# Second layer's feed-forward: rounding with an added and subtracted multiple of the grid step, and ACT in place of DVE for one copy

## What was changed

`fp4_round` divides by the scale as before. Then it takes the power of two of each quotient by masking its bits, raises that to at least 1, multiplies it by 1.5 x 2^22, adds the result to the quotient and takes it away again. This takes the place of seven comparisons with the midpoints, and of the steps that set the sign aside and put it back. The same function rounds the weights, the inputs and the products. In `ffn` the ring of PSUM banks no longer makes an exception for a single group: group 0, the only one of this layer, is copied by ACT. The other layers' feed-forwards have more groups, and their copies are assigned as before.

```diff
-    link(v.tensor_tensor(blk(a), blk(src), wide(rc), ALU.mult))
-    link(v.tensor_scalar(a.bitcast(U32), a.bitcast(U32), 0x7FFFFFFF, None, ALU.bitwise_and))
-
-    link(v.tensor_scalar(q, a, 5.0, 2.0, ALU.is_gt, ALU.mult))
-    for mid in (3.5, 2.5):
-        link(v.scalar_tensor_tensor(out=q, in0=a, scalar=mid, in1=q, op0=ALU.is_gt, op1=ALU.add))
-    link(v.tensor_scalar(q, q, 2.0, None, ALU.mult))
-    for mid in (1.75, 1.25, 0.75, 0.25):
-        link(v.scalar_tensor_tensor(out=q, in0=a, scalar=mid, in1=q, op0=ALU.is_gt, op1=ALU.add))
-    link(v.tensor_scalar(sc, sc, 0.5, None, ALU.mult))
-
-    link(v.scalar_tensor_tensor(out=q.bitcast(I32), in0=src.bitcast(I32), scalar=-2 ** 31, in1=q.bitcast(I32),
-                                op0=ALU.bitwise_and, op1=ALU.bitwise_or))
-    link(v.tensor_tensor(blk(out), blk(q), wide(sc), ALU.mult))
+    link(v.scalar_tensor_tensor(out=blk(a), in0=blk(src), scalar=1.0 - 2.0 ** -24, in1=wide(rc),
+                                op0=ALU.mult, op1=ALU.mult))
+    link(v.tensor_scalar(q.bitcast(U32), a.bitcast(U32), 0x7F800000, None, ALU.bitwise_and))
+    link(v.tensor_scalar(q, q, 1.0, 1.5 * 2.0 ** 22, ALU.max, ALU.mult))
+    link(v.tensor_tensor(a, a, q, ALU.add))
+    link(v.tensor_tensor(a, a, q, ALU.subtract))
+    link(v.tensor_tensor(blk(out), blk(a), wide(sc), ALU.mult))
...
-    ring = Ring([(k, "v" if len(groups) == 1 or k % 2 else "a") for k in range(len(groups))])
-    NQ = 16
+    ring = Ring([(k, "v" if k % 2 else "a") for k in range(len(groups))])
+    NQ = 9
```

## What the kernel has to compute

```python
BLOCK = 16
_GRID = jnp.array([0.0, 0.5, 1.0, 1.5, 2.0, 3.0, 4.0, 6.0])
_MID = jnp.array([0.25, 0.75, 1.25, 1.75, 2.5, 3.5, 5.0])
def fp4_quant_dequant(x):
    ...
    scale = jnp.max(jnp.abs(xb), axis=-1, keepdims=True) / 6.0
    scale = jnp.maximum(scale, jnp.float32(1e-12))
    xn = xb / scale
    idx = jnp.searchsorted(_MID, jnp.abs(xn))
    q = _GRID[idx] * jnp.sign(xn) * scale
...
gate = fp4_linear(x, w_gate)      # 128 -> 352
y = fp4_linear(x, w_up)           # 128 -> 352
h = silu(gate) * y
return fp4_linear(h, w_down)      # 352 -> 128
...
x = x + jnp.tanh(g_ffn[1]) * _L1_ffn_ref(_layernorm(x, axis=-1), ...)
```

## The kernel as it stood

| | before |
|---|---|
| time, median of 3 runs | 2495.47 us (2491.81 to 2497.37) |
| the profiled execution's own time | 2502.14 us |
| its span in the trace | 2500.4 us |
| PE, DVE, ACT, POOL busy | 1964.8, 1644.9, 1217.3, 917.0 us |
| mean granted clock of PE | 0.877 of full speed |
| 1417 to 1590 us, the stage of the change: PE, DVE, ACT busy | 41.7, 114.9, 9.4 us |

### Profiler output for the unedited kernel

One profiled execution on the slowest core, in us unless ns is written; L12 is line 12 of the kernel. 1 busy time (PEld: TensorE's weight loads), 2 busy tenths in 40 slices (PEclk: granted clock), 3 DMA queues, 4 the chain that ended last, 5 costly groups with the idle time before them and its releaser, 6 DMA issues. The chain is left out here.

```text
span 2500.4 us, 42216 instructions
## 1 busy us (share of the span) xinstructions
PE 1964.8 (79%) x15713; PEld 1386.0 (55%) x15713; DVE 1644.9 (66%) x3108; ACT 1217.3 (49%) x2050; POOL 917.0 (37%) x892
## 2 busy tenths in 40 slices
PE   3799999999999641999999623129999996994758
PEld 2455655655656431778888512117877784552535
DVE  3677778778777332788888876337888786443445
ACT  0455655655656210677777400017777774221312
POOL 0366566566566300577676300014322400000000
PEclk7799999999999775799999855559999997996979
DMA  1100000000000008554554000274444320004500
GB/s 54 48 12 23 14 13 19 18 12 14 23 1 1 1 17 132 119 131 107 142 136 114 1 0 0 68 126 113 126 112 111 99 69 1 1 0 117 147 16 7
DMA packets 82787, 141.66 MB, mean 57 GB/s; under 512 B 25392, under 2 KB 63368, under 8 KB 77868
## 3 DMA queue, kind: packets, MB, share of 16 engines
q1 hardware_dynamic: 78278, 119.75, 20.5%
q10 hardware_dynamic: 4326, 19.45, 3.0%
HBM read 111.43 MB, written 27.75 MB: 56 GB/s over the span
## 5 line engine op out<-in xcount | busy, mean ns | idle before, releaser
L759 DVE CUSTOM_DVE_ANT_0 attn_prob<-attn_score,attn_bias 100x1444 f32<-100x1444 f32 x256 | 425.4, 1662 | 175.0 <-PE attn_score L598 168.3
L698 ACT ACTIVATE attn_prob<-attn_prob,attn_nmax 100x1444 f32<-100x1444 f32 x256 | 383.9, 1499 | 109.5 <-DVE attn_nmax L759 100.0
L982 POOL TENSOR_TENSOR attn_acc<-attn_acc,attn_z 121x400 f32<-121x400 f32 (+2 forms) x352 | 366.5, 1041 | 71.1 <-ACT attn_z L1141 23.9
L608 PEld LDWEIGHTS attn_ring<-k_ident,attn_prob 100*121 100x121 f32 (+1 forms) x3072 | 371.4, 189 | 25.0 <-issue 2.4
L1019 PE MATMUL attn_score<-attn_Q,attn_kT 128*121 128x400 f32 (+2 forms) x832 | 357.6, 513 | 21.1 <-DVE attn_rm L1193 17.7
L1134 ACT ACTIVATE attn_z<-attn_score,attn_bias 121x400 f32<-121x400 f32 (+2 forms) x416 | 246.4, 593 | 256.8 <-PE attn_score L1019 253.7
L608 PE MATMUL attn_ring<-k_ident,attn_prob 100*121 100x100 f32 (+1 forms) x3072 | 369.5, 271 | 0.0
L1030 PE MATMUL attn_av<-attn_z,attn_V 121*128 121x400 f32 (+2 forms) x832 | 356.8, 514 | 0.0
L1197 DVE SCALAR_TENSOR_TENSOR attn_rm<-attn_score,attn_bias,attn_rm 121x400 f32<-121x400 f32 (+2 forms) x384 | 242.5, 632 | 166.8 <-ACT attn_z L1134 162.7
L598 PE MATMUL attn_score<-attn_stack,attn_Q 72*100 72x512 bf16 (+1 forms) x768 | 215.8, 391 | 40.1 <-DMA attn_stack<-k 37.5
L691 ACT COPY attn_pT<-attn_ring 121x400 f32<-121x400 f32 x384 | 188.0, 489 | 110.1 <-PE attn_ring L608 92.3
(11 more groups left out here) (450 smaller groups left out, 2760.3 us busy)
## 6 DMA issues: line engine op xcount, KB each, us to landing
attn_stack<-k SPq DMA_DIRECT2D x192, 270.8 KB
k<-attn_kparts SPq DMA_DIRECT2D x16, 1083.0 KB, 4.3
attn_ctxT<-ctxT ACTq DMA_DIRECT2D x14, 722.0 KB, 5.3
attn_kT<-ctxT SPq DMA_DIRECT2D x10, 722.0 KB, 8.5
attn_V<-in_ctx SPq DMA_DIRECT2D x10, 665.5 KB
ctxT<-attn_ctxT SPq DMA_DIRECT2D x8, 722.0 KB, 3.2
attn_ctx<-in_ctx SPq DMA_DIRECT2D x8, 665.5 KB
attn_mask<-in_mask_BxSxS_ik ACTq DMA_DIRECT2D x7, 564.1 KB
```

Of the source, the lines that this page charges most:

```text
L608: i_ = nc.tensor.transpose(ps[0:kc, x * T:(x + 1) * T], prob[:, s % NP, c0:c0 + kc], ident[0:T, 0:T])
L698: nc.scalar.activation(p, p, ACT.Exp, bias=nmax[:, n % 2, h:h + 1], scale=-1.0, accum_out=den[:, n % 2, h:h + 1]).then_inc(prob_ready, 1)
L759: v.tensor_tensor_reduce(prob[:, s % NP, :], s_ps[0:T, 0:S2], bias[n % 2][:], 1.0, FLT_MAX, ALU.add, ALU.min, nmax[:, n % 2, h:h + 1]).the ...
L982: nc.gpsimd.tensor_tensor(a[0:kc, :], a[0:kc, :], zz[0:kc, c, :], ALU.add).then_inc(summed, 1)
```

## On the chip

The kernel now needs 3.2% less time.

| | before | after |
|---|---|---|
| time, median | 2495.53 us (2491.81 to 2497.37, 4 runs) | 2414.66 us (2412.39 to 2415.93, 4 runs) |
| ratio to before | 1 | 0.9677, 95% interval 0.966 to 0.9694 |
| span of the profiled execution | 2500.4 us | 2412.3 us |
| first weight rounding to last update of the loop | 163.2 us | 82.6 us |
| of this, first products to last update | 109.8 us | 46.0 us |

The kernel is 81 us faster, and the stage of the change alone is 80.6 us shorter. The rest of the span moved by a few us in either direction (the stage also began 2.3 us earlier); over the same kernel's executions the span moves about as much. The two lines of the stage and of the loop are differences of start and end times in the timelines of the two traces.

What follows compares the result with a forecast made beforehand. DVE was taken to pace the second layer's feed-forward serially. Eight blocks at 7.7 us give 61, first rounding 3.4, inputs 7.2, weights 5.8 and 3.4: about 81 us off 2495.5, so 2415 us, range 2405 to 2427.

Steps and rivals of the forecast that it cites:

- The rounding outside the loop: Second layer's feed-forward, before the loop: new rounding saves 7.2 us on inputs, 5.8 and 3.4 us on weights, all serial.
- The rounding in the loop: Each 352-column rounding in the loop loses five full-width passes, one faster pass and a small one: about 3.4 us.
- The copy: Turned products' copy, moved to ACT, no longer stands behind the next rounding: DVE loses 0.47 us copy and 4.2 us waits.
- The two gains: Shorter rounding and moved copy together: eight loop blocks save 7.7 us each, 61 us, plus 3.4 us for the first rounding.
- A block of 5.2 us: Loop block falls from 12.9 to 5.2 us; DVE's about 5.0 and TensorE's about 5.3 us nearly even.
- A trip through PE and ACT that stays in series: Rival in the loop: TensorE's round trip stays serial with DVE, blocks 6 to 7 us, time 2421 to 2429; no separate chance.
- TensorE lose clock in the later layers: Strongest rival: less clock granted in the last two layers gives back 81 us, ending near 2502 us; no separate chance.

## Afterwards

### Why the prediction was right

The forecast was 2415 us in a range of 2405 to 2427, with 81 us gained; measured were 2414.66 us and 81 us. The main cause is that DVE set the pace of this stage and everything else ran in series with it, so that fewer DVE passes and a better place for one copy both shortened the path: the stage fell from 163.2 to 82.6 us, 80.6 us, and the rest of the kernel kept its time within a few us. That the totals agree to less than 1 us is luck, for in another job the same two kernels lay 87.2 us apart (2504.23 and 2417.04 us); the stage repeats better, 82.6 and 82.8 us in two traces of the changed kernel.

- **The rounding outside the loop, 16.4 us forecast.** The prediction counted five two-operand passes, a one-operand pass, a small one and the gaps as gone. In the traces the 768-column weight rounding lost 5.8 us (12.64 to 6.86), the 352-column one 3.4 and the 1024-column one 7.25. With these alone changed the kernel took 2480.07 us against 2498.65 us for the kernel before in the same job, and the stage was 17.1 us shorter. Right.
- **The rounding in the loop, 3.4 us in each block.** With the new rounding everywhere but the copy left on DVE, a block fell from 13.03 to 9.64 us and the kernel took 2449.54 us, against 2498.65 us for the kernel before in the same job. DVE's two waits in the loop stayed (34.3 against 34.6 us). Right.
- **The copy, 4.7 us in each block: 0.5 of its own and 4.2 of waits.** With ACT's copy and the old rounding the kernel took 2464.24 us (2498.65 us before, in the same job), the loop fell from 109.8 to 76.4 us, and DVE's two waits from 34.6 to 5.6 us. The cause is the order more than the engine: DVE's copy stood behind the next block's rounding, so the output products, the update and the next up products could begin only when DVE had nothing left to do beside them. With the copy still on DVE but ahead of the next products, the loop was 50.9 us, against 78.9 us with it behind and 46.0 us with ACT. Right.
- **The two gains add.** The rounding alone took 30.9 us from the loop, the copy alone 33.4, both together 63.8; the forecast for both was 64, eight blocks at 7.7 us and the first rounding. They touch different parts of a block.
- **A block of 5.2 us.** The loop's eight steps took 40.9 us, 5.1 each; the first, which has no update, took 4.83 us, the second 5.46, the others 5.02 to 5.21. The prediction took DVE's 5.0 us and TensorE's trip through ACT, put at 5.3 us, for nearly even, and that held for only a part of the blocks. Its 5.3 us came from rows at a mean granted clock of 0.57 of full speed in the loop. Where the changed kernel still ran at such a clock the trip was about as long as forecast and set three of four steps: at 0.57 a step took 5.46 us and DVE waited 0.35 us for ACT, and in a second trace two steps at 0.50 took 5.57 and 5.37 us with waits of 0.46 and 0.28 us. But the loop as a whole had a clock of 0.75 in the one trace and 0.64 in the other, and in all other steps DVE did not wait and set the block by itself. With one DVE pass less it took 4.46 us at a clock of 1.00, still without a wait, so at that clock the 5.3 us were too much by at least 0.8. This hardly touched the time: the waits for ACT come to 0.35 and 0.74 us in loops of 46.0 and 46.3 us. Making the output products twice cost the loop 0.9 us, all of it in such waits at clocks of 0.65 to 0.69.
- **The other ways out.** A trip through PE and ACT that stays in series (blocks of 6 to 7 us) did not come about. Nor did TensorE lose clock in the later layers: from the loop's end to the span's end it was 919.6 us at a mean granted clock of 0.87 before, 914.4 us at 0.88 after, and in a second trace of the changed kernel 918.3 us at 0.88.

A further step was found: rounding two blocks in one pass, with the loop written out and an unused ninth rounding dropped, took 2407.87 us against 2417.04 us for the changed kernel in the same job. How much of these 9 us each of the three brings was not separated.

### What to carry to other kernels

In a staggered loop, look at what an engine does between two waits: a short copy that stands behind a long chain of the same engine holds back all that follows it on the others, and the price is the whole trip (here 33.4 us for 3.8 us of copies), not the copy. Move it ahead of the chain or to an idle engine; the order counts first, and it can be tried without changing engines. And when a chain is serial and one engine sets it, count passes: each two-operand pass taken away came off the path almost whole.

### What the runs showed of the hardware

- In the kernel that rounds blocks in pairs, two updates of 0.35 us each, the second of which does not wait for the first, took 0.61 us, and two such products of 0.52 us took 0.94 us. The Trainium skill, "VectorE: DVE Perf Modes", section "Two Vector instructions with no wait between them", says that a held instruction starts only when every earlier Vector instruction has finished. By its rule these are not held, since all their operands start at partition 0, and the rows agree: the second begins before the first has ended.
- The loop's steps alternate, about 5.03 and 5.16 us in the changed kernel, and the products follow the update 0.26 us after its start in one half and about 0.4 us in the other. The longer gap falls where the loop's two-block body ends and begins again, so its branch may be the cause; this was not tried by itself.
- TensorE's granted clock in this loop was not fixed by the kernel: in two executions of the changed kernel its mean over the loop was 0.75 and 0.64 of full speed, and single steps had 0.50 to 1.00.
